# One gather of 60 edge rows per node and tile, the second half masked over itself

## The edit

The two blocks lie in one buffer of 60 slots, filled by one gather per tile that stands behind the second granule (of four chunks) of the next tile. It goes when both sums of the previous tile are done. The limit for the offset is E - 60, and only one offset per node is kept. ScalarE multiplies block 1 in place, so that VectorE's second sum reads it with the slots outermost, as the first does. ScalarE's shift of block 0 moves from the end of body i (tile i) to the start of body i (tile i-1), and VectorE's first maximum moves behind the one-hot matrices. The part left out belongs to a fallback that these inputs do not take.

```diff
--- before.py
+++ after.py
@@ -102,8 +102,8 @@
         rcnt = sb("rcnt", [P, NT], f32)
         blo = sb("blo", [P, NR, NT], f32)
         bhi = sb("bhi", [P, NR, NT], f32)
-        brow = sb("brow", [P, NR, NT + 1], u32)
-        bnow = sb("bnow", [P, NR], u32)
+        brow = sb("brow", [P, NT + 1], u32)
+        bnow = sb("bnow", [P, 1], u32)
         ctab = sb("ctab", [1, 3 * 64], i32)
         flags = sb("flags", [1, 2], i32)
 
@@ -111,7 +111,8 @@
         hotb = sb("hot", [P, KP * P * ST], f16)
         hot = hotb[:, :].rearrange("p (k n j) -> p k n j", k=KP, n=P)
         colS = sb("colS", [P, P, ST], f16)
-        xblk = [sb(f"xblk{r}", [P, K, F], f32) for r in range(NR)]
+        xblk2 = sb("xblk", [P, NR * K, F], f32)
+        xblk = [xblk2[:, r * K:(r + 1) * K, :] for r in range(NR)]
         xneg = sb("xneg", [P, K, F], f32)
         xown = sb("xown", [P, K, F], f32)
         mask = sb("mask", [P, NR, K], f32)
@@ -235,7 +236,7 @@
 
         low_copied = sem("low_copied")
         bidx = sem("bidx")
-        blk_in = [sem("blk_in0"), sem("blk_in1")]
+        blk_in = sem("blk_in")
         blk_used = [sem("blk_used0"), sem("blk_used1")]
         mask_ready, neg_done, own_done, neg_used, feat_ready = sem("mask_ready"), sem("neg_done"), sem("own_done"), sem("neg_used"), sem("feat_ready")
         fchain = sem("fchain")
@@ -437,19 +438,20 @@
             pool.wait_ge(sidx_ready, 1)
 
             blk_limit = pool.alloc_register("block_limit")
-            pool.reg_mov(blk_limit, E - K)
-
-            def gather_blocks(r, f):
+            pool.reg_mov(blk_limit, E - NR * K)
+
+            def gather_blocks(f):
 
                 if first(f):
-                    pool.wait_ge(bidx, 2)
+                    pool.wait_ge(bidx, 1)
                     pool.wait_ge(zeroed, 2)
                 else:
-                    pool.wait_ge(blk_used[r], f)
+                    pool.wait_ge(blk_used[0], f)
+                    pool.wait_ge(blk_used[1], f)
                 alone(pool)
-                pool.indirect_dma_start(xblk[r][:, :, :].rearrange("p k f -> p (k f)"), None, edge,
-                                        bass.IndirectOffsetOnAxis(ap=bnow[:, r:r + 1], axis=0),
-                                        bounds_check=blk_limit, oob_is_err=False).then_inc(blk_in[r], 16)
+                pool.indirect_dma_start(xblk2[:, :, :].rearrange("p k f -> p (k f)"), None, edge,
+                                        bass.IndirectOffsetOnAxis(ap=bnow[:, 0:1], axis=0),
+                                        bounds_check=blk_limit, oob_is_err=False).then_inc(blk_in, 16)
 
             def granule(u):
 
@@ -464,11 +466,10 @@
 
             for i in range(NT):
                 for q in range(GPT):
-                    if q == GPT // 2 and i >= 1:
-                        gather_blocks(1, i - 1)
                     granule(i * GPT + q)
-                gather_blocks(0, i)
-            gather_blocks(1, NT - 1)
+                    if q == 1 and i >= 1:
+                        gather_blocks(i - 1)
+            gather_blocks(NT - 1)
 
             redo = pool.value_load(flags[0:1, 0:1], min_val=0, max_val=1)
             with pool.If(redo):
...
@@ -550,7 +552,7 @@
 
                 if q == 0:
                     act.wait_ge(mask_ready, 2 * n + r + 1)
-                    act.wait_ge(blk_in[r], 16 * (n + 1))
+                    act.wait_ge(blk_in, 16 * (n + 1))
                     if not (first(n) and r == 0):
                         act.wait_ge(neg_used, 2 * n + r)
                 step = -(-K // BITES)
@@ -564,12 +566,12 @@
 
                 if q == 0:
                     act.wait_ge(mask_ready, 2 * n + r + 1)
-                    act.wait_ge(blk_in[r], 16 * (n + 1))
+                    act.wait_ge(blk_in, 16 * (n + 1))
                     if not first(n):
                         act.wait_ge(blk_used[r], n)
                 step = -(-K // BITES)
                 for k in range(q * step, min(K, (q + 1) * step)):
-                    last = nc.scalar.activation(xownT[:, :, k], xblk[r][:, k, :], ACT.Copy,
+                    last = nc.scalar.activation(xblk[r][:, k, :], xblk[r][:, k, :], ACT.Copy,
                                                 scale=mask[:, r, k:k + 1])
                 if q == BITES - 1:
                     last.then_inc(own_done, 1)
@@ -637,29 +639,29 @@
                 last.then_inc(sc_D, 1)
 
             def body(i, units, T, B, E_):
-                def second(q):
+                def both(r, q):
                     if T:
-                        shift_block(i - 1, 1, q)
+                        shift_block(i - 1, r, q)
 
                 def own(q):
                     if T:
                         own_part(i - 1, 1, q)
 
-                def next_first(q):
-                    if units:
-                        shift_block(i, 0, q)
-
+                both(0, 0)
+                both(0, 1)
                 if B:
                     stage_B(i - 2, 0)
                     stage_B(i - 2, 1)
-                second(0)
-                second(1)
+                both(0, 2)
+                both(0, 3)
+                both(1, 0)
+                both(1, 1)
                 if T:
                     stage_h(i - 1, i - 1)
-                second(2)
+                both(1, 2)
                 if B:
                     stage_B(i - 2, 2)
-                second(3)
+                both(1, 3)
                 if T:
                     stage_T(i - 1)
                 if B:
@@ -675,16 +677,9 @@
                     stage_A(i - 1)
                 if B:
                     stage_h2(i - 2)
-                if B:
                     stage_T2(i - 2)
-                next_first(0)
-                next_first(1)
-                if B:
                     stage_D(i - 2, 0)
-                next_first(2)
-                if B:
                     stage_D(i - 2, 1)
-                next_first(3)
 
             run(act, body)
 
@@ -1083,18 +1078,16 @@
             pro(ts(prev_n[:, 0:NCB - 1], prev[0:1, 1:NCB], -1.0, None, ALU.mult))
             reduce(fl[:, 6:7], prev[0:1, 1:NCB], AX.X, ALU.max)
             pro(reduce(fl[:, 7:8], prev_n[:, 0:NCB - 1], AX.X, ALU.max))
+            s, far = start[:, 0:NT], rcnt_tmp
+            pro(ts(browf, s, float(E - NR * K), None, ALU.min))
             for r in range(NR):
-                s, far = cntt, rcnt_tmp
-                pro(ts(s, start[:, 0:NT], float(K * r), None, ALU.add))
-                pro(ts(browf, s, float(E - K), None, ALU.min))
-                pro(tt(blo[:, r, :], s, browf, ALU.subtract))
-                pro(tt(bhi[:, r, :], end[:, :], browf, ALU.subtract))
-                pro(tt(far, s, end[:, :], ALU.is_ge))
-                pro(stt(browf, far, FAR, browf, ALU.mult, ALU.add))
-                pro(copy(brow[:, r, 0:NT], browf))
-            pro(nc.vector.memset(brow[:, :, NT:NT + 1], 0))
-            for r in range(NR):
-                copy(bnow[:, r:r + 1], brow[:, r, 0:1]).then_inc(bidx, 1)
+                pro(stt(blo[:, r, :], s, -float(K * r), browf, ALU.add, ALU.subtract))
+                pro(stt(bhi[:, r, :], end[:, :], -float(K * r), browf, ALU.add, ALU.subtract))
+            pro(tt(far, s, end[:, :], ALU.is_ge))
+            pro(stt(browf, far, FAR, browf, ALU.mult, ALU.add))
+            pro(copy(brow[:, 0:NT], browf))
+            pro(nc.vector.memset(brow[:, NT:NT + 1], 0))
+            copy(bnow[:, :], brow[:, 0:1]).then_inc(bidx, 1)
 
             dve.wait_ge(mcnt_T, 1)
             pro(reduce(fl[:, 1:2], pF[0:1, 256:256 + P], AX.X, ALU.max))
@@ -1147,8 +1140,9 @@
                     tt(xblk[r][:, :, :], xblk[r][:, :, :], pmask.unsqueeze(2).to_broadcast([P, K, F]), ALU.mult))
 
             def block_sum(n, r):
-                copy(bnow[:, r:r + 1], tile_of(brow[:, r, :], n + 1))
-                own = xblk[r][:, :, :].rearrange("p k f -> p f k") if r == 0 else xownT
+                if r == 0:
+                    copy(bnow[:, :], tile_of(brow, n + 1))
+                own = xblk[r][:, :, :].rearrange("p k f -> p f k")
                 reduce(part[:, r, 0, :], own, AX.X, ALU.add).then_inc(blk_used[r], 1)
 
             def features(link, n, t, s, m):
@@ -1205,12 +1199,12 @@
             def body(i, units, T, B, E_):
                 if T:
                     sum_halves(i - 1)
-                    block_max(i - 1, 0)
                 if units:
                     relative(i)
                     for k in range(KP):
                         one_hot(i, k)
                 if T:
+                    block_max(i - 1, 0)
                     block_own(i - 1, 0)
                     block_sum(i - 1, 0)
                 if E_:
```

More of the change, by code:

```diff
@@ L487, in _ @@
                 pool.wait_ge(blk_used[0], NT)
+                pool.wait_ge(blk_used[1], NT)
                 pool.indirect_dma_start(xblk[0][:, :, :].rearrange("p k f -> p (k f)"), None, edge,
```

## The computation

```python
h = max(layernorm(x), 0)
agg = segment_sum(h[src], dst)                      # 256 wide
g = relu(agg @ W_rel + b_rel + h @ W_root)          # 512 wide
gates = g @ W_ih.T + b_ih + b_hh                    # i, g, o used
x = x + (sigmoid(o) * tanh(sigmoid(i) * tanh(g_))) @ W_fc + b_fc
h = max(layernorm(x), 0)
out1 = segment_sum(edge_attr, dst)                  # 96 wide
out2 = segment_max(edge_attr, dst), 0 where no edge
out3 = out1 / max(count, 1)
x = x + relu(concat(h, out1, out2, out3, u) @ W1 + b1) @ W2 + b2 + h
```

## Where the time went without the edit

| what | before |
|---|---|
| time of the profiled execution, us | 2280.76 |
| its span, us | 2278.9 |
| TensorE matmul busy | 1967.9 us (86%) |
| VectorE busy | 1691.0 us (74%) |
| ScalarE busy | 1684.2 us (74%) |
| GpSimd busy | 1622.7 us (71%) |
| row gathers of L461 | 1563, 953 ns each, 1489.4 us busy |
| "issue" ahead of them | 468.7 us |
| block gathers of L450 | 98, 1009 ns each |
| ScalarE's wait for the block gathers | 237.4 us, 48 times |

### One profiled run, no edit

One profiled execution on the slowest core, in us unless ns is written; L12 is line 12 of the kernel. 1 busy time (PEld: TensorE's weight loads), 2 busy tenths in 40 slices (PEclk: granted clock), 3 DMA queues, 4 the chain that ended last, 5 costly groups with the idle time before them and its releaser, 6 DMA issues.

```text
span 2278.9 us, 45616 instructions
## 1 busy us (share of the span) xinstructions
PE 1967.9 (86%) x13766; PEld 1752.1 (77%) x13767; DVE 1691.0 (74%) x2666; ACT 1684.2 (74%) x5987; POOL 1622.7 (71%) x1689
## 2 busy tenths in 40 slices
PE   1447989989989989989989989989998989989987
PEld 1426878878778888878878878878887878878887
DVE  6976777777777777777777777777777777777773
ACT  3247778788688788788778778778778778778782
POOL 3677777777777777777777777777777777777720
PEclk8768999999999999999999999999999999999998
DMA  7745545545545555545555445455445455455420
GB/s 218 235 144 169 163 149 173 161 155 173 163 153 174 161 155 172 159 154 174 158 154 175 155 155 176 153 159 174 152 154 179 151 163 175 147 162 175 150 83 8
DMA packets 133194, 362.42 MB, mean 159 GB/s; under 512 B 34235, under 2 KB 70523, under 8 KB 123195
## 3 DMA queue, kind: packets, MB, share of 16 engines
q0 software_dynamic: 89136, 319.65, 44.7%
q1 hardware_dynamic: 36893, 35.57, 5.0%
q10 hardware_dynamic: 7120, 6.71, 0.9%
HBM read 378.79 MB, written 12.85 MB: 172 GB/s over the span
## 4 chain that ended last, share of the span: by engine, by line
POOL 47%; issue 21%; DVE 10%; ACT 9%; PE 7%; DMA 4%; SPq 0%; DVEq 0%; POOLq 0%; ACTq 0%
POOL rows L461 44%; ACT xneg L558 6%; DMA xblk<-in_edge,bnow 4%; PE pB L711 4%; POOL xblk L450 3%; ACT xown L572 2%; DVE part L1152 2%; DVE hot L1129 1%; PE pF L711 1%; PE acc L711 1%; DVE xblk L1147 1%; DVE st L959 1%; DVE zT L1021 1%; ACT zT L635 1%; DVE gio L1011 1%
## 5 line engine op out<-in xcount | busy, mean ns | idle before, releaser
L461 POOL DMA_INDIRECT rows<-hsplit,sidxT x1563 | 1489.4, 953 | 480.9 <-issue 468.7
L558 ACT ACTIVATE xneg<-xblk,neg 128x96 f32<-128x96 f32 x2940 | 840.8, 467 | 322.7 <-DMA xblk<-in_edge,bnow 237.4
L711 PEld LDWEIGHTS pB<-h1T,Wih 128*128 128x128 f32 x4704 | 588.7, 206 | 42.2 <-issue 31.4
L711 PE MATMUL pB<-h1T,Wih 128*128 128x128 f32 x4704 | 598.9, 290 | 17.6 <-issue 14.0
L711 PE MATMUL acc<-rows,hot 128*128 x1764 | 422.1, 385 | 44.2 <-DMA rows<-hsplit,sidxT 30.7
L572 ACT ACTIVATE xown<-xblk,mask 128x96 f32<-128x96 f32 x1470 | 409.1, 462 | 0.0
L1143 DVE TENSOR_REDUCE part<-xneg 128x96 f32<-128x2880 f32 x98 | 309.0, 3153 | 90.0 <-ACT xneg L558 79.2
L711 PEld LDWEIGHTS acc<-rows,hot 128*128 128x128 f16 x1764 | 241.0, 138 | 166.3 <-issue 58.1
L711 PE MATMUL pB<-featT,W1e 96*128 96x128 f32 x2352 | 281.5, 277 | 0.2 <-ACT featT L513 0.2
L711 PEld LDWEIGHTS pB<-featT,W1e 96*128 96x128 f32 x2352 | 277.1, 194 | 5.4 <-ACT featT L513 0.4
L604 ACT ACTIVATE gio<-pB,gb 128x128 f32<-128x128 f32 x588 | 171.5, 362 | 141.9 <-PE pB L711 141.6
(11 more groups left out here) (191 smaller groups left out, 1837.3 us busy)
## 6 DMA issues: line engine op xcount, KB each, us to landing
rows<-hsplit,sidxT POOLq DMA_INDIRECT x1563, 2.7
xa<-in_x SPq DMA_DIRECT2D x49, 128.0 KB, 2.6
xf<-in_x SPq DMA_DIRECT2D x49, 128.0 KB
out<-ob SPq DMA_DIRECT2D x49, 128.0 KB
rows<-in_x SPq DMA_DIRECT2D x6, 896.0 KB, 8.1
Wih<-in_wih SPq DMA_DIRECT2D x3, 1024.0 KB, 9.4
hsplit<-W1h ACTq DMA_DIRECT2D x2, 896.0 KB, 6.9
hsplit<-W ACTq DMA_DIRECT2D x2, 896.0 KB, 4.1
```

What stands on the lines that cost most here:

```text
L461: pool.indirect_dma_start(rows[:, (u * GR + j) % RC, :], None, hsplit, bass.IndirectOffsetOnAxis(ap=sidxT[:, u * GR + j:u * GR + j + 1], a ...
L558: last = nc.scalar.activation(xnegT[:, :, k], xblk[r][:, k, :], ACT.Identity, bias=neg[:, r, k:k + 1])
L711: return nc.tensor.matmul(o, l, r, start=a, stop=b)
```

## A guess before measuring

One buffer closes a loop of 13.6 + 10.1 + 3.2 + 12.1 + 11.1 + 5.2, 55.3 us per tile against 42.63; 48 loops at 12.7 us more add about 610 us, plus start and end: 2880 us, range 2740 to 3000.

## Measured

Run time went up by 22.4%.

The changed kernel takes 2789.9 us (median of 4 runs, 2785.93 to 2794.01) against 2279.04 us for the kernel before: a ratio of 1.2238 with a 95% interval of 1.2219 to 1.2256, 511 us more. The profiled execution took 2794.01 us, its span is 2792.3 us.

A forecast was written before the change was run, and what follows sets the result against it.

The forecast's parts named there:

- one block gather fewer: On GpSimd: one of a tile's two block gathers goes, about 1.3 us with its issue, 64 us over 49 tiles.
- The prediction's rival: The loop fits behind GpSimd's row gathers, which set the pace with one instruction less: 2215 us; chance of faster 0.04.
- gather issued to first shift: Gather of 60 rows for every node: twice the median landing of 6.8 us, 13.6 us.
- shift of block 0 with two gate stages: On ScalarE: 30 shifts take 8.4 us, two gate stages among them about 1.8, together 10.1 us.
- maximum, single xneg: The single xneg makes ScalarE wait for the maximum, 3.15 us, entered in the sum as 3.2.
- start of shift 1 to start of masking: Read from the kernel before, 1012.06 to 1024.15: 12.1 us.
- to the end of layer norm and second maximum: From the masking's start, layer norm and second maximum end 11.1 us later, after the masking's end (8.6 us).
- second sum, and the next gather's start: Second sum, slots outermost, costs 5.1 us as the first does; 5.2 us stands in the loop's sum.
- a later first gather: At the kernel's start: the first gather stands ten microseconds later.
- a last tile that can't overlap its blocks: At the kernel's end: the last tile can't overlap its blocks, some 10 us more.
- if the masking ended last: Case in which ScalarE's masking rather than the layer norm ends last: a loop of about 53 us.
- get idle time and stay off: TensorE gets idle time and stays off the path; no size given.

## Review

### Why the prediction was right, and where its size was off

**The main cause.** The changed kernel is 511 us slower (2789.9 against 2279.04 us) because its one buffer of 60 slots makes a closed loop: the gather waits for both sums of the tile before, and all block work waits for the gather. One round of that loop measured 52.7 us, where the tile's pace before was 42.6 us. With a second buffer and nothing else taken back the kernel took 2363.3 us, 427 us less. (To make room for the buffer, that kernel multiplied the edge features by other weights of the same shape, so its output differs.)

**How the 511 us divide.** By ratios to the kernel before, step by step from it to the changed one: the in-place masking and the sum with the slots outermost, alone, 0.9994, nothing; the new order of ScalarE's and VectorE's stages, alone, 1.0341, some 78 us; with both, and two gathers of 30 rows that wait together for both sums, 1.1332, another 226 us; one gather of 60 rows in their place, 1.2238, the last 206 us. This way of counting depends on the sequence: with a second buffer the one gather cost nothing that shows, 2363.3 us against 2360.8 us with two. That holds although the one gather moves more, since it cannot skip the second 30 rows of a node of few edges: 348.97 MB went through GpSimd's DMA queue, against 319.65 MB with two. The one gather costs only where its whole landing stands in the loop.

**What is saved is not on the path.** The prediction said that one block gather fewer spares GpSimd 1.3 us per tile, 64 us in all. GpSimd is indeed less busy (1570.4 for 1622.7 us), but it stands idle before each block gather for 11.9 us. Even with a second buffer the saving did not come back, since in the new order another loop sets the pace, through ScalarE's shifts, VectorE's maximum and TensorE's gate matmuls: with the order alone the kernel took 2359.8 us. The prediction's rival, 2215 us if the loop had fitted behind GpSimd's row gathers, did not come out in either kernel that had this order and two buffers (2363.3 and 2360.8 us). The prediction never priced the order by itself; the loop that it added up has the stages in their new order, and that loop is longer than the one that the order alone makes.

**The loop, term by term.** The prediction added up one round of the loop, from gather to gather. Beside its terms stands what the trace of the changed kernel has in one tile, us:

| step | forecast | measured |
|---|---|---|
| gather issued to first shift | 13.6 | 10.8 |
| shift of block 0 with two gate stages | 10.1 | 9.7 |
| maximum, single xneg | 3.2 | 3.3 |
| start of shift 1 to start of masking | 12.1 | 12.0 |
| to the end of layer norm and second maximum | 11.1 | 11.0 |
| second sum, and the next gather's start | 5.2 | 5.9 |
| loop | 55.3 | 52.7 |

**The term that was mis-sized** is the landing. The prediction took twice the median of a 30-row gather, 2 x 6.8 = 13.6 us; the gather of 60 rows landed in 10.7 us in the median. The 6.8 us were themselves a mixture: in the kernel before, the gathers of the first block, which fetch 30 rows for every node, landed in 7.1 us in the median, and those of the second block, which skip some nodes, in 6.3. So from 30 rows for every node to 60 the landing grew by 3.6 us and not by 7.1: it has a part that does not grow with the bytes, and doubling counts that part twice. The Trainium skill gives, in "DMA: Bandwidth & Descriptors", section "Anatomy of one DMA — SWDGE (gpsimd) path", a fit of 2.0 us plus the bytes at 436 GB/s; for 2.95 MB (128 x 60 x 384 bytes) that is an estimate of 8.8 us, for half of it 5.4 us. The traces agree with the difference of the two, 3.4 us by the fit and 3.6 us measured. Both measured landings, 7.1 and 10.7 us, are some 2 us longer than the fit, in stretches in which row gathers are issued to the same DMA engines; whether that is the reason was not tried. The smaller last term went the other way: the next gather starts 0.8 us after the sum ends, where 0.1 was counted.

Over the kernel the loop measured 53.3 us in the mean, 2.0 less than forecast; 48 times that is 96 us, and the forecast of 2880 us was 90 us too high. The prediction also put some 10 us each on a later first gather and on a last tile that can't overlap its blocks. The first gather did stand 7.8 us later (136.1 against 128.3 us), but from the last tile's first gather to the end of the span it was 98.2 us against 101.1 before, so at the end nothing was added. Its terms come to about 2900 us, a little more than the 2880 us that it named. 2789.9 us lies within its range of 2740 to 3000.

**Was it the layer norm that ended last?** The prediction said that layer norm and second maximum would end later than ScalarE's masking, and that the loop would be about 53 us if the masking ended last. In the changed kernel they did end later, 1460.4 against 1457.9 us in the loop shown. With the second maximum moved ahead of the layer norm, which lets the masking end last, the kernel took 2685.5 us and the loop was 51.3 us: 1.4 us shorter than in the changed kernel in the stretches shown, 2.2 us by the times (104 us over 48 loops). The forecast difference between the two cases was 2.3.

**TensorE did not stay wholly off the path.** The prediction said that it would get idle time and stay off. It did get idle time, 75% busy where it had been 86%. But the layer norm that ends last waits for TensorE's product with W_fc: VectorE stood 2.81 us for it in the loop shown, and 139.9 us over the kernel in 49 waits. The forecast time hardly suffered, since its 11.1 us were read from a stretch before with the same wait in it. With the second maximum moved ahead of the layer norm, VectorE had that maximum to do in the meantime, and no such wait stood in the loop read there.

**A split would have helped the loop.** The Trainium skill says in "Perfetto Trace Analysis", section "DMA Optimizations", that splitting a DMA "may allow some to start sooner". The runs agree: with two gathers of 30 rows behind the common wait the first shift began 6.9 us after the first gather instead of 10.8, and the kernel took 2584.3 instead of 2789.9 us.

### What to carry to other kernels

Before two buffers with waits of their own are merged into one, add up the way from the load's start through landing and all work on the data to the next load: with one buffer no two parts of it overlap, and if the sum (here 52.7 us) is above the pace of the engine that set the time (42.6 us), the whole difference is paid for each tile. An instruction less on the busiest engine is worth its duration only as long as that engine stays on the path. And when a change also reorders stages, price the order alone: here it cost 3.4% without any added work.

### What the runs showed of the hardware

**TensorE's granted clock fell in the loop shown.** Before it was 0.96 in the stretch 1006 to 1049 us, and 0.97 or 0.98 in three stretches of 500 us. After the change it was 0.88 or 0.89 in four such stretches. Within one loop it was (busy time and instructions of each engine, granted clock, share of the DMA engines, GB/s):

```profile
core 0: us, PE busy (x) PEld busy (x) DVE busy (x) ACT busy (x) POOL busy (x), PEclk, DMA share, GB/s
...
1419.00:1424.50 5.50, 5.13 (x32) 4.37 (x30) 3.92 (x4) 0.02 (x1) 4.28 (x5) 1.00 0.93 389
1424.50:1431.00 6.50, 3.40 (x10) 1.85 (x11) 0.00 (x0) 6.50 (x25) 4.96 (x6) 0.79 0.51 157
1431.00:1437.50 6.50, 3.10 (x25) 2.91 (x23) 3.30 (x2) 3.20 (x13) 4.74 (x5) 0.94 0.36 102
1437.50:1442.30 4.80, 0.00 (x0) 0.00 (x0) 4.68 (x3) 4.80 (x18) 3.80 (x4) 0.61 0.37 109
1442.30:1450.00 7.70, 7.63 (x47) 6.92 (x48) 5.91 (x8) 6.94 (x27) 5.69 (x6) 0.80 0.48 136
1450.00:1458.00 8.00, 8.00 (x58) 7.14 (x57) 4.36 (x17) 8.00 (x31) 3.81 (x4) 1.00 0.34 98
```

1.00 is the level of 2.4 GHz, and the 0.61 is a mixture of it and 1.2 GHz in a stretch in which TensorE did nothing. The clock was 0.79 in the stretch in which TensorE was busy for 3.40 of 6.50 us and lowest where it did nothing; it was still 0.80 in the next, with TensorE busy for 7.63 of 7.70 us, and 1.00 in the one after. With the lower clock TensorE's busy time rose by 129 us (1967.9 to 2096.9) for the same number of matmuls. The loop shows little of it: its terms other than the landing come out within 0.7 us of the forecast, which was taken from rows at 0.96. In the kernels with two buffers and the new order, where TensorE is on the chain, its clock was 0.93 and 0.91 over the span, and what part of their 3.4% is clock was not tried.

**Writing in place was a little quicker.** ScalarE's masking of one slot took 361 ns in the median over itself and 462 ns into the buffer with the slots innermost, but such instructions overlap: the busy time of all 1470 fell only from 409.1 to 399.4 us. VectorE's sum of that block took 5.15 us instead of 3.14.
